# Loading and checking the mask in eight pieces through four places, with one flag and one branch instead of two, in a gated cross-attention and feed-forward block on eight cores

## The chip, the cores and the metric

The kernel runs on one Trainium2 chip, on all 8 of its cores. Each core computes one batch element of eight, with the same weights and mask, and the cores exchange nothing. The metric is the device time of the slowest core, in microseconds (us).

## What is computed

For each batch element, with x and the context c of 1024 rows by 512 features, the reference is (cut to what matters):

```python
x = x + tanh(g_xattn) * xattn(layernorm(x), c, c, mask)
x = x + tanh(g_ffn) * ffn(layernorm(x))

def xattn(q, k, v, mask):
    qp, kp, vp = relu(q @ Wq + bq), relu(k @ Wk + bk), relu(v @ Wv + bv)
    scores = relu(qp @ kp.T)
    return relu((scores / sqrt(512) + mask) @ vp)

def ffn(x):                      # weights int / 127, hidden width 1536
    return (silu(x @ Wg.T) * (x @ Wu.T)) @ Wd.T
```

There is no softmax, so scores @ vp is qp @ (kp.T @ vp) and the kernel never forms the 1024 x 1024 scores. The mask that is drawn is all zeros, and the integer weights lie within 127. The kernel doesn't take either for granted: it reads the whole mask (4 MB) and finds its largest absolute value, and does the same with the weights. For a mask that isn't zero, or weights that one pass doesn't hold exactly, it has other code.

## The kernel before, in words

All matmuls are 128x128 by 128x512 in a 32-bit format that keeps part of a number's bits, so operands are split into a "hi" and a "lo" part: ScalarE (ACT) writes hi with a copy, VectorE (DVE) subtracts to get lo, and TensorE (PE) runs three matmuls (hi x hi, hi x lo, lo x hi) for each product (`three_pass`, L706 to L708).

On PE the work of a core is one fixed order:

- keys and values of tiles 0 to 3, then `keys_values(4)` to `keys_values(7)` (24 matmuls each), mixed with `meet(t)` (12 matmuls each), which adds kp.T @ vp of tile t to the four `acc` banks of PSUM.
- after `meet(4)`: the flag of the mask is transposed (L763), then `turn(0, j)` transposes the normalised rows of x (L757), four transposes for each of four tiles, two tiles here and two behind `meet(5)`. Then `meet(6)`, `meet(7)` and `query(0, e)`, 48 matmuls.
- `If` the mask isn't zero, else `attention(False)`: `attend(0)` (48 matmuls, with `turn(1, j)` of the next rows inside it), `query(1, e)`, and `attend(1)` with `turn(2, j)` and the transposition of the second flag.
- `If` the weights need it, else `ffn(False)`: gate, up and down products, 136 us long, on the same engine.

A group of matmuls goes to one of four PSUM banks by its place in the list `ring`; the bank comes free when the group four places earlier has been read (`free_bank`). So in the ring of before `turn(0, 1)` waits until the keys of tile 7 have been staged, as the mask flag takes a place ahead of it.

On DVE, also in one fixed order: `keys_values(i)` adds the bias and writes `staged` (L491), and makes the lo parts (L496); `check_mask` (L502) reduces a piece of the mask to its largest absolute value. It stands behind tiles 1, 3, 4 and 5. `norm_scale` and `normalise` (L528 to L543) normalise x; `check_down` (L507) checks the down weights. On ACT `check_weights` (L407) squares and sums a 768 KB piece of the gate and up weights.

The transfers: SP's queue brings the attention's weights, context and biases. The mask follows in four transfers of 1 MB, all to one place, the upper half of `rows`, so each is issued when the one before has been checked; x follows in two halves. GpSimd (POOL) subtracts the lo part of Wq (L321) and issues the down weights (three of 1 MB, each behind a transfer of the mask) and, when all of x is there, the gate and up weights (eight of 768 KB).

The flag is made so: DVE reduces the maxima into a column (`largest`, L512), PE transposes it, DVE reduces the row and compares (`set_flag`, L516 and L518), and each engine loads the value and branches. As `If` stands first, the code for the general case lies directly behind the branch, and the code that runs is jumped to.

```python
pe.wait_ge(flag_set, 1)
with pe.If(pe.value_load(general[0][0:1, 0:1], min_val=0, max_val=1) == 1):
    attention(True)
with pe.Else():
    attention(False)
```

Of the kernel before, what the change touches and what calls it, by code (L numbers as in the profile page):

```python
# [18 lines left out]
def build(nc, x, ctx_t, mask_t, packed, w_q, w_k, w_v, b_k, b_v, wg_t, wu_t, wd_t, out):  # L19
    f32, f32r, i32, bf16 = mybir.dt.float32, mybir.dt.float32r, mybir.dt.int32, mybir.dt.bfloat16  # L20
    ALU = mybir.AluOpType
# [5 lines left out]
    P = 128  # L27
# [11 lines left out]
    MASK_LOADS = 4  # L39
    MASK_T = KT // MASK_LOADS  # L40
# [40 lines left out]
    with es:  # L81
# [53 lines left out]
        small = sb("small", [P, 5 + MASK_LOADS + WEIGHT_CHECKS + 5])  # L135
        tg, tg_ffn = small[:, 2:4], small[:, 4:5]
        mask_max = small[:, 5:5 + MASK_LOADS]
        weight_max = small[:, 5 + MASK_LOADS:5 + MASK_LOADS + WEIGHT_CHECKS]
        f0 = 5 + MASK_LOADS + WEIGHT_CHECKS
        top = [small[:, f0 + n:f0 + n + 1] for n in (0, 1)]  # L140
        general = [small[:, f0 + 2 + n:f0 + 3 + n].bitcast(i32) for n in (0, 1)]
# [12 lines left out]
        mask_loaded = sem("mask_loaded")  # L154
# [14 lines left out]
        flag_max, flag_set = sem("flag_max"), sem("flag_set")  # L169
# [54 lines left out]
        def mask_piece_used(u, t, j):  # L224

            return (acc_ready, acc_count(OUT_ROUND + u, j)) if t == KT - 1 else (mask_used, (u * (KT - 1) + t) * TILES + j + 1)
# [13 lines left out]
        def _(sp):  # L240
# [13 lines left out]
            for m in range(MASK_LOADS):  # L254
                if m:
                    sp.wait_ge(mask_checked, m)
                else:
                    sp.wait_ge(first_split, FIRST)
                sp.dma_start(mask_slot, mask_t[m * MASK_T * P:(m + 1) * MASK_T * P, :].rearrange("(t p) n -> p t n", p=P)) \
                    .then_inc(mask_loaded, 16)  # L260
                if m == 0:
                    for c in range(DC):
                        sp.wait_ge(wq_split, c + 1)
                        sp.dma_start(rows[:, c, :], x[c * P:(c + 1) * P, :]).then_inc(x_loaded[c], 16)
            sp.wait_ge(mask_checked, MASK_LOADS)
            for t in range(TILES, KT):
                sp.dma_start(rows[:, t, :], x[t * P:(t + 1) * P, :]).then_inc(x_loaded[t], 16)
# [14 lines left out]
            sp.wait_ge(flag_set, 1)  # L282
            with sp.If(sp.value_load(general[0][0:1, 0:1], min_val=0, max_val=1) == 1):
                mask_pieces()
                sp.wait_ge(mask_split, UNITS * KT * TILES)

            def store(b, j):
                t = b * TILES + j
                for h, cols in enumerate(result_parts(b, j)):
                    sp.wait_ge(acc_free, acc_count(FFN_ROUND + b, j) + h)  # L290
                    sp.dma_start(out[t * P:(t + 1) * P, cols], rows[:, t, cols]).then_inc(stored[t], 16)
# [13 lines left out]
            sp.wait_ge(flag_set, 2)  # L305
            with sp.If(sp.value_load(general[1][0:1, 0:1], min_val=0, max_val=1) == 1):
# [11 lines left out]
        def _(pool):  # L318
            for c in range(DC):
                pool.wait_ge(wq_hi_done, c + 1)  # L320
                pool.tensor_tensor(wq_lo[:, c, :], rows[:, c, :], wq_hi[:, c, :].bitcast(f32), ALU.subtract) \  # L321
                    .then_inc(wq_split, 1)
# [627 lines left out]
```

## Time and profile before

| | us |
|---|---|
| median of 3 runs | 275.78 (274.95 to 276.24) |
| the profiled execution, its own time | 277.85 |
| its span, first to last instruction of the slowest core (core 6) | 276.0 |
| spans of all eight cores | 267.0 to 276.0 |
| PE busy | 259.0 (94%) |
| DVE, ACT, POOL busy | 129.2, 94.7, 11.9 |
| bytes moved by DMA | 23.95 MB, mean 87 GB/s |

The profiled execution's own time is its span and 1.85 us around it, and lies 2.07 us above the median of the runs. Starts of an instruction in the profile are counted from the first instruction of its core. PE's matmuls overlap, so a row's duration of 390 ns stands for 227 ns from one start to the next at the full clock; an idle time in square brackets is that of the engine just ahead of the row, with what ended it.

### The profile page before, as it was taken

The numbers are of one execution on the slowest core, as the hardware profiler recorded it, in microseconds if no ns is written. First come the engines' busy times: TensorE is split into PE (matmuls) and PEld (weight loads), VectorE is DVE, ScalarE is ACT, GpSimd is POOL, SyncE is SP. The second block draws the span as 40 slices with busy tenths as digits, with TensorE's granted clock in tenths as the row PEclk, the third lists the DMA queues.
The fourth block names the chain that finished last, engine by engine and source line by source line (L and its number), as shares of the span: only waits on it lengthen the run. The fifth ranks groups of instructions, "written<-read, shape, count | busy, mean of one in ns | idle before, by whom it ended". The sixth has DMA issues, their size and how long they took to land.

```text
span 276.0 us, 2904 instructions; the slowest of 8 cores (267.0 to 276.0 us)
## 1 busy us (share of the span) xinstructions
PE 259.0 (94%) x1134; PEld 212.2 (77%) x1134; DVE 129.2 (47%) x211; ACT 94.7 (34%) x155; POOL 11.9 (4%) x19
## 2 busy tenths in 40 slices
PE   7499999989499969999989999999999999999995
PEld 5388888868388848888868888888888888888883
DVE  1463597294968464186445444222225322233234
ACT  2454321320143922959254432231212121222220
POOL 0001501001060000000000000000000000000000
PEclk9689999999979989999999999999999999999999
DMA  6989635873949930000000000000001200000004
GB/s 112 306 263 298 172 81 113 263 172 137 298 148 291 361 126 1 0 2 0 2 7 0 0 1 1 2 0 0 2 0 43 109 0 2 0 0 0 2 0 152
DMA packets 9510, 23.95 MB, mean 87 GB/s; under 512 B 784, under 2 KB 1168, under 8 KB 9488
## 3 DMA queue, kind: packets, MB, share of 16 engines
q1 hardware_dynamic: 6752, 14.23, 16.6%
q0 software_dynamic: 2736, 9.44, 12.0%
q8 instruction: 13, 0.21, 0.3%
q14 instruction: 9, 0.07, 0.1%
HBM read 21.56 MB, written 2.10 MB: 86 GB/s over the span
## 4 chain that ended last, share of the span: by engine, by line
PE 77%; DMA 12%; DVE 7%; ACT 1%; issue 1%; DVEq 0%; SPq 0%; ACTq 0%
PE bank L864 32%; DMA rows<-mask_t_dram 8%; PE acc L878 8%; PE acc L877 8%; PE acc L706 4%; PE acc L707 4%; PE acc L708 4%; DVE small L502 3%; DMA raw<-ctx_t_dram 3%; PE bank L708 3%; PE bank L707 3%; PE bank L706 3%; PE bank L757 2%; PE bank L805 1%; PE bank L808 1%
## 5 line engine op out<-in xcount | busy, mean ns | idle before, releaser
L672 DVE TENSOR_TENSOR staged<-bank,staged 128x512 f32<-128x512 f32 x24 | 16.6, 692 | 64.6 <-PE bank L864 62.2
L864 PE MATMUL bank<-turned,gate_up 128*128 128x512 f32 x192 | 45.5, 390 | 0.8 <-issue 0.8
L864 PE MATMUL bank<-shared,gate_up 128*128 128x512 f32 x192 | 45.1, 389 | 0.0
L864 PEld LDWEIGHTS bank<-turned,gate_up 128*128 128x128 f32 x192 | 36.0, 188 | 8.7 <-issue 1.2
L864 PEld LDWEIGHTS bank<-shared,gate_up 128*128 128x128 f32 x192 | 36.0, 188 | 7.5
L877 PE MATMUL acc<-ffn_down,value_hidden 128*128 128x512 f32 x96 | 37.7, 393 | 0.0
L878 PE MATMUL acc<-ffn_down,value_hidden 128*128 128x512 f32 x96 | 37.4, 390 | 0.0
L464 ACT ACTIVATE value_hidden<-staged 128x512 fp32r<-128x512 f32 x24 | 15.2, 632 | 46.6 <-DVE staged L672 46.6
L459 ACT ACTIVATE staged<-bank 128x512 f32<-128x512 f32 x24 | 14.4, 598 | 42.6 <-PE bank L864 42.6
L674 DVE TENSOR_TENSOR value_hidden<-staged,value_hidden 128x512 fp32r<-128x512 f32 x24 | 16.6, 692 | 19.5 <-ACT value_hidden L464 19.5
L878 PEld LDWEIGHTS acc<-ffn_down,value_hidden 128*128 128x128 f32 x96 | 18.0, 188 | 3.6
L877 PEld LDWEIGHTS acc<-ffn_down,value_hidden 128*128 128x128 f32 x96 | 18.0, 188 | 3.6
L706 PE MATMUL acc<-shared,key_query 128*128 128x512 f32 x32 | 13.6, 424 | 2.7 <-DVE key_query L479 2.7
L363 ACT ACTIVATE key_query<-staged 128x512 fp32r<-128x512 f32 x8 | 5.1, 632 | 29.3 <-DVE staged L491 23.0
L706 PE MATMUL acc<-value_hidden,key_query 128*128 128x512 f32 x32 | 13.4, 417 | 0.0
L706 PE MATMUL bank<-gate_up,shared 128*128 128x512 f32 x32 | 12.6, 392 | 0.8 <-DVE staged L491 0.8
L707 PE MATMUL acc<-shared,key_query 128*128 128x512 f32 x32 | 13.2, 412 | 0.0
L707 PE MATMUL acc<-value_hidden,key_query 128*128 128x512 f32 x32 | 13.1, 409 | 0.0
L708 PE MATMUL acc<-value_hidden,key_query 128*128 128x512 f32 x32 | 13.0, 408 | 0.0
L708 PE MATMUL acc<-shared,key_query 128*128 128x512 f32 x32 | 13.0, 407 | 0.0
L502 DVE TENSOR_REDUCE small<-rows 128x1 f32<-128x2048 int32 x4 | 9.1, 2283 | 8.2 <-DMA rows<-mask_t_dram 8.2
L708 PE MATMUL bank<-gate_up,shared 128*128 128x512 f32 x32 | 12.5, 389 | 0.0
(100 smaller groups left out, 374.1 us busy)
## 6 DMA issues: line engine op xcount, KB each, us to landing
rows<-mask_t_dram SPq DMA_DIRECT2D x4, 1024.0 KB, 8.8
ffn_down<-wd_t_dram POOLq DMA_DIRECT2D x3, 1024.0 KB, 8.1
gate_up<-wu_t_dram POOLq DMA_DIRECT2D x4, 768.0 KB, 13.1
gate_up<-wg_t_dram POOLq DMA_DIRECT2D x4, 768.0 KB, 13.9
rows<-x_dram SPq DMA_DIRECT2D x8, 256.0 KB, 4.8
out_dram<-rows SPq DMA_DIRECT2D x7, 256.0 KB, 2.1
rows<-w_k_dram SPq DMA_DIRECT2D x2, 512.0 KB, 8.4
raw<-ctx_t_dram SPq DMA_DIRECT2D x2, 512.0 KB, 10.1
```

What stands on the lines that cost most here:

```text
L459: nc.scalar.activation(staged[:, n % BANKS, :], bank[place["g", b, c] % BANKS][:, :], ACT.Silu, scale=DEQUANT).then_inc(silu_done, 1)
L464: nc.scalar.activation(hid_hi[:, n % HID_SLOTS, :], staged[:, n % BANKS, :], copy).then_inc(hid_hi_done, 1)
L502: nc.vector.tensor_reduce(mask_max[:, m:m + 1], mask_slot.bitcast(i32), AX.XY, ALU.max, apply_absolute_value=True).then_inc(mask_checked, 1)
L672: nc.vector.tensor_tensor(s, bank[place["u", b, c] % BANKS][:, :], s, ALU.mult).then_inc(hid_full, 1)
L674: nc.vector.tensor_tensor(hid_lo[:, n % HID_SLOTS, :], s, hid_hi[:, n % HID_SLOTS, :].bitcast(f32), ALU.subtract).then_inc(split_done, 2)
L706: mm(dst, lh, rh, start=first, stop=False)
L707: mm(dst, lh, rl, start=False, stop=False)
L708: return mm(dst, ll, rh, start=False, stop=final)
L757: last = nc.tensor.transpose(dst[:, c * P:(c + 1) * P], raw[:, j, c * P:(c + 1) * P], identity[:, :])
L864: last = mm(dst[:, :], left, right, start=(i == 0 and not large), stop=(i == len(terms) - 1))
L877: mm(acc[j][:, :], hid_hi[:, n % HID_SLOTS, cols], ffn_down[:, c, :], start=(c == 0 and not large), stop=False)
L878: last = mm(acc[j][:, :], hid_lo[:, n % HID_SLOTS, cols], ffn_down[:, c, :], start=False, stop=(c == HC - 1))
```

## The change

- The mask is loaded in eight pieces of 512 KB (128 rows of it each) to four places, two in `raw` and two in `rows`, and the first four are issued as soon as the context's and Wq's parts have been taken from there. Piece m + 4 is issued when piece m has been checked. DVE checks two pieces at a time, behind tiles 3, 4, 5 and 6.
- The first half of x goes to the upper half of `rows` (helper `row(t)`), so it is issued ahead of the mask instead of behind its first transfer.
- Wq's lo part is made on DVE, between those of the context, instead of on POOL.
- POOL issues the two EARLY gate and up pieces first, then the three of down (each behind a check of the mask), then the other six, with no wait for x.
- The two flags are one, made by four small instructions on DVE (`flag_column`) when the mask, the down weights and all eight pieces of gate and up have been checked, behind the lo parts of `turn(1, 3)`; `check_weights` stands earlier on ACT for it. The flag's transposition on PE stands between `turn(1, 3)` and `scores(0, 2)`, where `scores(u, e)` is a quarter of what `attend(u)` was.
- There is one branch, behind `scores(0, 3)`, and the test is turned round: `attention(False)` and `ffn(False)` lie directly behind it.

```diff
-    ring = kv_order + [("mask flag",)] + [("z", 0, j) for j in range(TILES)] + [("q", 0, e) for e in range(DC)]
-    ring += [("z", 1, j) for j in range(TILES)] + [("q", 1, e) for e in range(DC)]
-    ring += [("z", 2, j) for j in range(TILES)] + [("weight flag",)]
+    ring = kv_order + [("z", 0, j) for j in range(TILES)] + [("q", 0, e) for e in range(DC)]
+    ring += [("z", 1, j) for j in range(TILES)] + [("flag",)] + [("q", 1, e) for e in range(DC)]
+    ring += [("z", 2, j) for j in range(TILES)]
...
-        mask_slot = rows[:, TILES:KT, :].rearrange("p (t u) n -> p t (u n)", t=MASK_T)
+        mask_slots = [t[:, n:n + 2, :].rearrange("p u n -> p (u n)") for t in (raw, rows) for n in (0, 2)]
...
+        def row(t):
+            return rows[:, (t + TILES) % KT, :]
...
+            sp.wait_ge(first_split, FIRST)
+            for t in range(TILES):
+                sp.dma_start(row(t), x[t * P:(t + 1) * P, :]).then_inc(x_loaded[t], 16)
+            for m in range(KT):
+                if m >= MASK_SLOTS:
+                    sp.wait_ge(mask_checked, m - MASK_SLOTS + 1)
+                elif m < 2:
+                    sp.wait_ge(ctx1_split, 2 * m + 2)
+                else:
+                    sp.wait_ge(wq_split, 2 * m - 2)
+                sp.dma_start(mask_slots[m % MASK_SLOTS], mask_t[m * P:(m + 1) * P, :]).then_inc(mask_loaded[m % MASK_SLOTS], 16)
+            sp.wait_ge(mask_checked, KT)
...
+            for i, n in enumerate(gate_up_order):
+                if i < len(EARLY):
+                    pool.wait_ge(mask_checked, 2)
+                    pool.wait_ge(group_ready, ready_count(("v", TILES - 1)))
+                else:
+                    pool.wait_ge(group_ready, ready_count(("v", KT - 1)))
...
+                if i == len(EARLY) - 1:
+                    for m in range(DOWN_LOADS):
+                        pool.wait_ge(mask_checked, KT - DOWN_LOADS + 1 + m)
...
             for e in range(DC):
                 query(0, e)
-                if e < 2:
-                    check_weights(e)
+                check_weights(3 + e)
+            z_part(1, 0)
+            z_part(1, 1)
+            check_weights(7)
+            z_part(1, 2)
+            z_part(1, 3)
...
+            def flag_column():
+                dve.wait_ge(mask_checked, KT)
+                dve.wait_ge(down_squared, 1)
+                dve.wait_ge(weight_checked, 2 * DC)
+                nc.vector.tensor_reduce(mask_top, mask_max, AX.X, ALU.max).then_inc(tops_ready, 1)
+                nc.vector.tensor_reduce(weight_top, weight_max, AX.X, ALU.max).then_inc(tops_ready, 1)
+                dve.wait_ge(tops_ready, 2)
+                nc.vector.tensor_scalar(mask_top, mask_top, 0.0, None, ALU.is_gt).then_inc(tops_ready, 1)
+                dve.wait_ge(tops_ready, 3)
+                dve.wait_ge(flags_cleared, 1)
+                nc.vector.scalar_tensor_tensor(out=flags[:, 0:1], in0=weight_top, scalar=EXACT * EXACT, in1=mask_top,
+                                               op0=ALU.is_ge, op1=ALU.max).then_inc(flag_max, 1)
...
-            turn_flags(0, ("mask flag",))
             turn(0, 0)
             turn(0, 1)
...
+            scores(0, 0)
+            turn(1, 0)
+            turn(1, 1)
+            scores(0, 1)
+            turn(1, 2)
+            turn(1, 3)
+            turn_flags()
+            scores(0, 2)
+            scores(0, 3)
...
+            pe.wait_ge(flag_set, 1)
+            with pe.If(pe.value_load(general[0:1, 0:1], min_val=0, max_val=1) == 0):
+                attention(False)
+                ffn(False)
+            with pe.Else():
+                attention(True)
+                ffn(True)
```

The order of the instructions on PE behind `query(0, 3)`, before (`query_w` is Wq, `shared` holds kp.T @ vp, `key_query` the projected queries; the first three rows are the last product of the query):

```order
L706 MATMUL bank<-turned,query_w 128x512
L707 MATMUL bank<-turned,query_w 128x512
L708 MATMUL bank<-turned,query_w 128x512
L846 TENSOR_LOAD small [waits flag_set]
L846 ISA x2
L846 COMPARE_AND_BRANCH
L706 MATMUL acc<-shared,key_query 128x512 [waits acc_free,split_done]
```

Of the change, on PE, the place of the flag between `turn(1, 3)` and `scores(0, 2)`:

```order
L767 MATMUL bank<-const,raw 128x128 [waits z_ready,staged_q]
L767 MATMUL bank<-const,raw 128x128 x3
L773 MATMUL bank<-const,flags 128x128 [waits flag_max,split_done]
L716 MATMUL acc<-shared,key_query 128x512 [waits split_done]
L717 MATMUL acc<-shared,key_query 128x512
L718 MATMUL acc<-shared,key_query 128x512
```

Before, the branch stood between the query and its first use, and the row behind it was reached by a jump. Now the branch stands behind 24 further matmuls (`scores(0, 2)` and `scores(0, 3)`), and the flag's transposition stands ahead of these and waits for `flag_max`.

On DVE at the same place, of the change:

```order
L479 TENSOR_TENSOR key_query<-staged,key_query 128x512 [waits hi_done]
L626 TENSOR_TENSOR small<-small 128x3 [waits down_checked]
L479 TENSOR_TENSOR turned<-bank,turned 128x4x128 [waits hi_done] x4
L515 TENSOR_REDUCE small<-small 128x1 [waits weight_checked,down_squared,mask_checked]
L516 TENSOR_REDUCE small<-small 128x1
L518 TENSOR_SCALAR small<-small 128x1 [waits tops_ready]
L521 SCALAR_TENSOR_TENSOR flags<-small 128x1 [waits flags_cleared,tops_ready]
L527 TENSOR_REDUCE small<-bank 1x1 [waits group_ready]
```

Here the four lo parts of `turn(1, j)` (`turned<-bank`) come first and the column of the flag (L515 to L521) behind them; before, a flag's one reduction stood ahead of the lo parts of its turn.

## Rows read from the trace of the kernel before

**Rows 1.** Spans and granted clock, the shortest core and the longest.

```profile
core 4: 267.0 us, clock 0.994
...
core 6: 276.0 us, clock 0.974
```

**Rows 2.** PE in time, core 6: start, duration, engine, line, operation, [idle before, releaser].

```profile
34.98 0.39 PE L706 MATMUL bank<-gate_up,shared 128*128 128x512 f32 x1
...
60.44 0.50 PE L706 MATMUL bank<-gate_up,shared 128*128 128x512 f32 x1 [0.82 <-DVE staged L491]
...
76.15 0.66 PE L757 MATMUL bank<-const,raw 128*128 128x128 f32 x4 [3.65 <-DVE staged L491]
...
80.99 1.04 PE L757 MATMUL bank<-const,raw 128*128 128x128 f32 x8
...
87.33 0.39 PE L706 MATMUL bank<-turned,query_w 128*128 128x512 f32 x1
...
97.98 0.39 PE L708 MATMUL bank<-turned,query_w 128*128 128x512 f32 x1
...
101.05 0.66 PE L706 MATMUL acc<-shared,key_query 128*128 128x512 f32 x1 [2.68 <-DVE key_query L479]
...
105.47 1.03 PE L757 MATMUL bank<-const,raw 128*128 128x128 f32 x8
...
140.05 7.53 PE L864 MATMUL bank<-turned,gate_up 128*128 128x512 f32 x32 [0.79 <-issue]
```

**Rows 3.** Stretches of core 6: length, five engines busy, PE's clock, DMA share, GB/s.

```profile
60.00:72.40 12.40, 11.85 (x53) 9.49 (x53) 8.37 (x14) 2.43 (x5) 0.74 (x1) 1.00 0.71 206
...
77.00:81.00 4.00, 4.00 (x13) 3.08 (x12) 2.67 (x6) 1.33 (x3) 3.98 (x8) 0.57 0.31 95
...
81.00:98.00 17.00, 17.00 (x81) 14.20 (x79) 10.59 (x22) 10.01 (x17) 0.28 (x1) 1.00 1.06 335
...
101.00:105.00 4.00, 3.95 (x10) 3.13 (x11) 3.97 (x3) 0.00 (x0) 0.00 (x0) 0.57 0.01 4
```

**Rows 4.** DVE in time, core 6: a mask check and what follows it.

```profile
66.08 2.29 DVE L502 TENSOR_REDUCE small<-rows 128x1 f32<-128x2048 int32 x1 [3.64 <-DMA rows<-mask_t_dram]
...
68.47 0.17 DVE L539 RECIPROCAL moments<-moments 128x4 f32<-128x4 f32 x1
...
68.67 1.92 DVE L543 TENSOR_SCALAR raw<-rows,moments 128x512 f32<-128x512 f32 x4
...
75.42 1.28 DVE L491 TENSOR_TENSOR staged<-bank,bias_kv 128x512 f32<-128x512 f32 x2
...
82.25 1.29 DVE L479 TENSOR_TENSOR turned<-bank,turned 128x512 fp32r<-128x512 f32 x2 [2.55 <-ACT turned L367]
```

**Rows 5.** The page, DMA issues of the mask: count, KB each, median us to landing.

```profile
rows<-mask_t_dram SPq DMA_DIRECT2D x4, 1024.0 KB, 8.8
```

**Rows 6.** Two gaps of PE on cores 0 and 7, with a stretch around each.

```profile
73.18 1.11 PE L757 MATMUL bank<-const,raw 128*128 128x128 f32 x4 [2.67 <-DVE staged L491]
...
72.40:81.00 8.60, 7.82 (x35) 6.64 (x36) 6.08 (x14) 3.23 (x6) 4.26 (x8) 0.80 0.88 305
...
74.07 0.66 PE L757 MATMUL bank<-const,raw 128*128 128x128 f32 x4 [2.41 <-DVE staged L491]
...
72.40:81.00 8.60, 6.93 (x37) 5.88 (x38) 7.43 (x15) 3.23 (x6) 4.26 (x8) 1.00 0.77 276
```

**Rows 7.** Branch instructions: PE's first (cores 6, 0), PE's second, DVE's first.

```profile
L846 PEldq COMPARE_BRANCH  x1: 5823/5823/5823, 95.0 to 95.0; - x1
...
L846 PEldq COMPARE_BRANCH  x1: 3847/3847/3847, 91.8 to 91.8; - x1
...
L908 PEldq COMPARE_BRANCH  x1: 3583/3583/3583, 136.3 to 136.3; - x1
...
L637 DVEq COMPARE_BRANCH  x1: 72/72/72, 105.8 to 105.8; - x1
```

**Rows 8.** ACT in time, core 6: one check of a gate or up piece.

```profile
91.56 1.47 ACT L407 ACTIVATE bias_kv<-gate_up 128x1536 bf16<-128x1536 f32 x1
```

More of the change, by code:

```diff
@@ L134, in build @@
         flags = sb("flags", [P, P])
[L135 removed]
+        small = sb("small", [P, 5 + KT + WEIGHT_CHECKS + 5])
         tg, tg_ffn = small[:, 2:4], small[:, 4:5]
[L137 to L141, printed above, removed]
+        mask_max = small[:, 5:5 + KT]
+        weight_max = small[:, 5 + KT:5 + KT + WEIGHT_CHECKS]
+        f0 = 5 + KT + WEIGHT_CHECKS
+        mask_top, weight_top, top = (small[:, f0 + n:f0 + n + 1] for n in range(3))
+        general = small[:, f0 + 3:f0 + 4].bitcast(i32)
         eps = small[:, f0 + 4:f0 + 5]
@@ L416, in _ @@
             square_root(1)
+            check_weights(2)
             for e in range(DC):
@@ L604, in _ @@
                 normalise(1, j)
-            for e in range(DC):
-                query(0, e)
-            check_down(1)
-            check_down(2)
+            for n in range(DOWN_LOADS):
+                query(0, n)
+                check_down(n)
+            query(0, 3)
             dve.wait_ge(down_checked, DOWN_LOADS)
@@ L611, in _ @@
                                     ALU.mult).then_inc(down_squared, 1)
+            for j in range(TILES):
+                z_part(1, j)
+            flag_column()
+            set_flag()
             def attention(masked):
-                for j in range(TILES):
-                    z_part(1, j)
                 if masked:
@@ new lines, in scores @@
+            def scores(u, e):
+                pe.wait_ge(split_done, ready_count(("q", u, e)))
+                for j in range(TILES):
+                    if e == 0:
+                        pe.wait_ge(acc_free, acc_count(OUT_ROUND + u - 1, TILES - 1 if u == 0 else j))
+                    cols = slice(j * P, (j + 1) * P)
+                    last = three_pass(acc[j][:, :], qp_hi[:, e, cols], qp_lo[:, e, cols], kv_hi[:, e, :], kv_lo[:, e, :],
+                                      e == 0, e == DC - 1)
+                    if e == DC - 1:
+                        last.then_inc(acc_ready, 1)
@@ new lines, in masked_values @@
+            def masked_values(u):
+                for t in range(KT):
+                    for j in range(TILES):
+                        pe.wait_ge(mask_split, piece_count(u, t, j))
+                        mm(acc[j][:, :], mask_hi, vp_hi[:, t, :], start=False, stop=False, skip_group_check=True)
+                        mm(acc[j][:, :], mask_hi, vp_lo[:, t, :], start=False, stop=False, skip_group_check=True)
+                        mm(acc[j][:, :], mask_lo, vp_hi[:, t, :], start=False, stop=t == KT - 1, skip_group_check=True) \
+                            .then_inc(mask_used, 1)
@@ L842, in attention @@
                     query(1, e)
-                attend(1, masked)
-            pe.wait_ge(flag_set, 1)
-            with pe.If(pe.value_load(general[0][0:1, 0:1], min_val=0, max_val=1) == 1):
-                attention(True)
-            with pe.Else():
-                attention(False)
+                scores(1, 0)
+                turn(2, 0)
+                turn(2, 1)
+                scores(1, 1)
+                turn(2, 2)
+                turn(2, 3)
+                scores(1, 2)
+                scores(1, 3)
+                if masked:
+                    masked_values(1)
             def gate_up_group(b, c, large):
```

196 lines of the change are left out of this document (71 added, 125 removed).

## The prediction

> **What bounds the kernel now.** The spans come first [rows 1]: the cores do the same work, yet lie between 267.0 and 276.0 us, and the longest has the lower mean clock, 0.974 against 0.994. PE is busy 94% of the time on the page, and in the chain of waits nearly every piece from the feed-forward part on is PE. That part starts on core 6 at 140.05 [rows 2] and takes the other 136 us, and the change leaves it alone. So I read PE up to 140.05 and ask what it loses.
>
> A matmul starts every 0.227 us at the full clock: from 87.33 to 97.98 there are 47 steps [rows 2]. Four transposes of a tile cost 0.44: in rows of eight, 80.99 to 81.86. Now count. From 34.98 to the end of the query at 98.21 (97.98 and one step) PE runs 240 matmuls and four tiles of transposes, 54.4 + 1.7 = 56.1 us, and takes 63.2: it loses 7.1. From 98.21 to 101.05 it does nothing: 2.8. From 101.05 to 140.05 it runs 144 matmuls, eight tiles and a flag, 32.6 + 3.5 + 0.1 = 36.2, and takes 39.0: it loses 2.8. In all 12.7 us.
>
> The rows say where. The gap ahead of 60.44 and the one ahead of 76.15 are both put down to DVE's `staged` [rows 2], and DVE was late because it stood in front of a transfer of the mask: the check at 66.08 had waited 3.64 for it, and the staging that frees the bank for `turn(0, 1)` came at 75.42 [rows 4]. After the second gap and after the one ahead of 101.05 the clock granted is 0.57 [rows 3], mostly the 1.2 GHz level; until 98 it is 1.00, that of 2.4. The first 12 matmuls behind 101.05 take 4.42 us up to 105.47, against 2.72 at the full clock: 1.7 lost to the clock each time. The gap ahead of 101.05 is named after a DVE row, but the branch instruction of PE itself lasts 5.82 us, 95.0 to 100.8, on core 6 and 3.85 on core 0; the second branch lasts 3.58, while DVE's first takes 0.07 [rows 7]. The branch is issued some 3 us before PE has finished what is queued, so 3.58 shows as 0.79 idle ahead of 140.05 and 5.82 as 2.68 [rows 2, 7]. The long one lies where DMA moves 335 GB/s [rows 3].
>
> **The change, part by part.**
>
> *Mask.* The 4 MB are the same. A 1 MB piece took 8.8 us from issue to landing [rows 5], and only one could be under way, so DVE met it. Now four are, and pieces 6 and 7 are issued when checks 2 and 3 end. Rebuilding DVE's order with the durations of rows 4 (half of 2.29 for a check of 1024 columns, 1.15 each), I get checks 2 and 3 over at 53.0, and checks 6 and 7 at 64.3: 11 us for 512 KB, where 1 MB needed 8.8. DVE then stages tile 7 by 70.0, some 5 us earlier, ahead of `turn(0, 2)`, which now is the first to need it, at 74. The 7.1 us go. Their bounds: all of it, or, if a gap of the size of the first (0.98 from start to start) stays, 6.1. I take 7.1.
>
> *Wq's lo parts* cost DVE four more operations of 0.6 us (half of 1.29 [rows 4]) between 20 and 29 us, before it has tile 0 to stage, and take as much from POOL. I put them at nothing; a late Wq on one core could push tile 0 by 1 us.
>
> *The branch.* It now stands behind 24 matmuls that don't need it, and the code that runs follows it. DVE sets the flag some 7 us before PE gets there. What a branch on PE costs that isn't taken no row shows: between 0.07 (DVE's [rows 7]) and 3.58, of which 3 us are hidden, so 0 to 0.8 on the path. I take 0: the row nearest to a branch that doesn't jump is the short one, and anything under 3 us is hidden by what PE has queued. The 2.84 go, with the 1.7 of slow clock behind it, and the 1.07 left at 140.05 (2.8 less 1.7).
>
> The Trainium skill (Runtime: NRT & Kernel Launch, Instruction fetch mechanics) says that a taken branch to code outside the prefetched window waits for a DMA fetch of it; by that rule a branch that falls through costs nothing, and the rows on PE, 3.6 to 5.8 us, agree with it. The Trainium skill (Advanced Engine Details and Errata, Control Flow Timing) puts a compare-and-branch at about 108 ns; were that all, there would be nothing to win at either gap, the sum would be −3.1 and the time 272.7. DVE's 0.07 is near that figure and PE's rows are not, so on PE the rows decide.
>
> *The new wait.* The flag's transposition on PE stands right behind `turn(1, 3)` and waits for a column that DVE makes only after the lo part of that same tile. Nothing PE does can cover it: 24 matmuls of scores are queued behind it. The same link in the trace: transposes end at 81.86, and the lo parts on DVE at 83.54 [rows 2, 4], 1.7 us. Then three dependent small steps of 0.20 (68.47 to 68.67 [rows 4]), 0.6. PE stands for 2.3 us, from 98.3 to 100.6. From above: ACT must have made all eight weight checks of 1.47 [rows 8] by then, the last directly between the turn's two pairs. I have it end at 97.4, 0.6 ahead of its need. If x's second half or a weight lands 2 to 3 us late, the wait is 4 to 5. I take 2.3.
>
> *The clock after it.* A gap of 2.67 on core 0 leaves the stretch at 0.80, one of 2.41 on core 7 leaves it at 1.00 [rows 6]. 2.3 is nearer to the second, but the wait comes on all eight cores and the slowest counts, so I take the fall, 1.7, with 0 as the other bound.
>
> *Order of the weights.* POOL issues the EARLY pieces at about 43 instead of 77, the down pieces from 61 to 67 and the other six from 67. About 8.2 MB are then open, and at 335 GB/s [rows 3] the last lands at 91.5. The last check needs it at 96.
>
> *Sum*, from the profiled execution's 277.85: −7.1 − 2.8 − 1.7 − 1.1 + 2.3 + 1.7 = −8.7, so 269.15, and a span of 267.3. The median of the runs lies 2.07 below that execution: 267.1.
>
> **Rivals.**
>
> 1. *The clock holds.* As forecast, without the 1.7: 265.4. For it: the 2.41 on core 7. Against it: the eight draws. 0.20.
> 2. *The flag waits longer.* ACT or a weight is 2 to 4 us late, and the wait is 4 to 6, with the fall of the clock: 268.8 to 270.8. For it: ACT has no idle time from 80 to 97 in my order, and all that it has lies ahead of the flag. 0.23.
> 3. *It doesn't do what it says.* DVE still meets the mask (512 KB that take as long as 1 MB and start later than I think), or the branch still fetches. Half of the 7.1 stays, or 0.8: 267.9 to 270.7. The Trainium skill (DMA: Bandwidth & Descriptors, Bandwidth) advises batches of 1 MiB or more. By it the smaller pieces are the poorer ones; no run here shows a mask piece of 512 KB yet. 0.10.
> 4. *Slower.* The one flag holds PE until the last gate or up piece has landed. Before, the second flag stood 27 us later. The place is `check_weights(7)` on ACT. PE then starts again 3.7 us after the landing (1.47 of check, 1.7 less what the pair before has done, 0.6). A loss begins when the wait passes 2.3 + 8.7 = 11 us, so when the last piece lands after 105.6. At the 206 GB/s of the stretch from 60 to 72.4 [rows 3] 8.2 MB from 67 on land at 106.8, and the time is 277; I name 278. Against it: in that stretch the DMA share is 0.71 and the queues ran dry, while with work in them they gave 335. 0.04.
>
> **How the numbers follow.** The forecast has 0.40 (266 to 268.5), the rivals 0.20, 0.23, 0.10 and 0.04; 0.03 is for losses elsewhere that go too (PE starts on core 6 with 10 us of waiting). The range reaches from 264.8, just below rival 1, to 270.8, the end of rival 2. A measurement of this kernel tells a difference of about 0.5% (1.4 us) from none. Faster takes all but rival 4 and a little of 3: 0.93; same 0.04; slower 0.03.
>
> **What would show it.** On PE, no gap to DVE's `staged` near 60 and 72; the query ends near 91 on core 6; a gap of 2.3 ahead of the flag's transposition, with a clock below 1 in the 4 us behind it on the slowest core; a branch of well under 3 us and no idle time at it; the feed-forward part starts at 131.4 instead of 140.05. DVE's check rows show no wait for the mask's transfers behind tile 4. Wrong would be: a wait for `staged` that stays, a flag wait over 4 us, a branch of 3 us or more with idle time, or spans that still spread over 9 us.

## The result, and the profile after

Measured in turn on one chip, the kernel before took 275.94 us (median of 16 runs) and the changed one 273.04 (16 runs, 270.86 to 275.30). The ratio is 0.9883, with a 95% interval of 0.9854 to 0.9911: 1.2% faster. The direction is as forecast. The gain is 2.9 us where 8.7 were forecast, and 273.04 lies above the range (264.8 to 270.8) and 5.9 above the 267.1 of the prediction. The profiled execution of the changed kernel took 271.83, with a span of 270.0 on core 3. In a few executions, of the kernel before as of others, the cores of one die are granted a clock of 0.81 to 0.89 and take 285 to 303 us; the ratios leave these out, with others over 1.5% above the fastest, and so are not always the quotient of the medians beside them.

The cores of the changed kernel, each with its span and its mean clock, against those of [rows 1]:

```profile
core 0: 265.9 us, clock 0.994
core 1: 269.6 us, clock 0.978
core 2: 266.9 us, clock 0.987
core 3: 270.0 us, clock 0.981
core 4: 267.6 us, clock 0.985
core 5: 269.5 us, clock 0.978
core 6: 269.6 us, clock 0.981
core 7: 267.2 us, clock 0.985
```

The spread is 4.1 us where it was 9 (a spread that stays over 9 was a sign of being wrong), yet even the shortest core is only 1 us below the shortest of before. Something that all cores pay has been added. Three stretches of core 3, in the columns of [rows 3]:

```profile
16.00:96.00 80.00, 80.00 (x367) 66.48 (x366) 60.05 (x95) 37.94 (x62) 6.71 (x11) 1.00 0.76 230
100.00:106.00 6.00, 4.88 (x12) 3.91 (x13) 1.32 (x7) 0.00 (x0) 0.00 (x0) 0.50 0.00 1
106.00:137.00 31.00, 31.00 (x145) 25.76 (x144) 15.93 (x30) 14.30 (x23) 0.00 (x0) 0.99 0.00 1
```

From 16 to 96 us PE is never idle, at the full clock: both gaps to `staged` of [rows 2] and the gap at the first branch are gone, on all eight cores. All that core 3 loses there lies between 97 and 106. PE in time, core 3:

```profile
78.92 0.39 PE L716 MATMUL bank<-turned,query_w 128*128 128x512 f32 x1
...
96.14 1.04 PE L767 MATMUL bank<-const,raw 128*128 128x128 f32 x8
101.12 0.45 PE L773 MATMUL bank<-const,flags 128*128 128x128 f32 x1 [3.95 <-DVE flags L521]
101.22 0.78 PE L716 MATMUL acc<-shared,key_query 128*128 128x512 f32 x1
101.79 0.63 PE L717 MATMUL acc<-shared,key_query 128*128 128x512 f32 x1
102.22 0.63 PE L718 MATMUL acc<-shared,key_query 128*128 128x512 f32 x1
...
132.90 1.30 PE L883 MATMUL bank<-turned,gate_up 128*128 128x512 f32 x5
```

The first matmul of the query starts at 78.92 instead of 87.33, and the feed-forward part at 132.90 instead of 140.05; 1.4 us of either is that core 3 enters this stretch earlier than core 6 of before did. In front of the flag's transposition PE stands for 3.95 us, and behind it a matmul starts every 0.43 us (101.79 to 102.22) instead of every 0.227: the clock is at 1.2 GHz. DVE on core 3, first its last mask check, then what leads to the flag:

```profile
61.82 2.34 DVE L502 TENSOR_REDUCE small<-rows 128x1 f32<-128x1024 int32 x2
...
83.94 2.48 DVE L617 TENSOR_TENSOR shared<-acc,shared 128x512 fp32r<-128x512 f32 x4 [6.04 <-ACT shared L422]
...
96.77 0.68 DVE L479 TENSOR_TENSOR key_query<-staged,key_query 128x512 fp32r<-128x512 f32 x1
97.37 0.15 DVE L626 TENSOR_TENSOR small<-small 128x3 f32<-128x3 f32 x1
97.44 1.28 DVE L479 TENSOR_TENSOR turned<-bank,turned 128x512 fp32r<-128x512 f32 x2
99.16 1.29 DVE L479 TENSOR_TENSOR turned<-bank,turned 128x512 fp32r<-128x512 f32 x2 [0.44 <-ACT turned L365]
100.37 0.15 DVE L515 TENSOR_REDUCE small<-small 128x1 f32<-128x8 f32 x1
...
100.81 0.16 DVE L521 SCALAR_TENSOR_TENSOR flags<-small 128x1 f32<-128x1 f32 x1
```

The mask no longer holds DVE anywhere: checks 6 and 7 are over at 64.16 (forecast: 64.3). But the lo parts of the last turned tile end at 100.37, some 3.4 us behind PE's turn, where 1.7 was forecast, since DVE is late, and it is late because ACT was. ACT on core 3 and, in the last line, the same row on core 0:

```profile
81.85 1.49 ACT L407 ACTIVATE bias_kv<-gate_up 128x1536 bf16<-128x1536 f32 x1 [3.61 <-DMA gate_up<-wg_t_dram]
83.24 0.19 ACT L407 ACTIVATION_READ_ACCUMULATOR bias_kv<-gate_up 128x1 f32 x1
83.33 2.04 ACT L422 ACTIVATE shared<-acc 128x512 fp32r<-128x512 f32 x4
...
79.68 1.49 ACT L407 ACTIVATE bias_kv<-gate_up 128x1536 bf16<-128x1536 f32 x1 [1.26 <-DMA gate_up<-wg_t_dram]
```

The third weight check (`check_weights(2)`) stands on ACT ahead of the four copies that DVE needs for `shared`, and waits 3.61 us for a gate piece; on core 0 it waits 1.26. The flag wait follows it on all eight cores. Where the check waits 1.0 to 1.3 us (cores 2, 7 and 0) the flag waits 2.18 or 2.19; with 1.8, 1.9, 2.1, 3.0 and 3.6 us at the check (cores 5, 4, 1, 6 and 3) it waits 2.83, 3.06, 3.32, 3.54 and 3.95. The piece in question was issued at 65.2 on core 3, the first of six that are then on their way together, and landed at 81.8. The page's transfers (KB each, median us to landing), beside [rows 5]:

```profile
gate_up<-wg_t_dram POOLq DMA_DIRECT2D x4, 768.0 KB, 19.8
...
raw<-mask_t_dram SPq DMA_DIRECT2D x4, 512.0 KB, 5.5
rows<-mask_t_dram SPq DMA_DIRECT2D x4, 512.0 KB, 5.7
```

Last, the branch and the end. The branch instructions of PE on core 3 (ns, first and last start), then the stores of the output, issue and landing, on core 3 of the changed kernel:

```profile
L927 PEldq COMPARE_BRANCH  x2: 88/1990/3891, 104.8 to 261.3; - x2
...
L289 SPq DMA_DIRECT2D out_dram<-rows x9: 332/332/1294, 205.0 to 266.5; - x9
...
DMA to landing us min/median/max: 2.1/2.1/3.5
```

The same of the kernel before, core 6:

```profile
L291 SPq DMA_DIRECT2D out_dram<-rows x9: 332/332/439, 212.3 to 273.8; - x9
...
DMA to landing us min/median/max: 1.8/2.0/2.1
```

The branch that is not taken lasts 0.088 us. The row of 3.89 us at 261.3 is the jump over the general case, which now stands at the end of PE's program. At that time the last stores are issued: the last takes 1.29 us to issue, not 0.44, and one lands after 3.5 us, where none took over 2.1. On the eight cores the longest issue is 1.2 to 1.7 us and the latest landing 3.5 to 4.4, against 0.43 to 0.44 and 2.1 before. From the start of the feed-forward part to the end of the span all cores of before took 135.93 to 136.07 us; now they take 137.08 to 137.85.

**A measure used below.** From the first matmul of `keys_values(4)` (34.98 on core 6 of before, 33.57 on core 3 after) to the start of the feed-forward part, a core of the changed kernel needs 92.64 us if nothing is lost (all eight cores of one experiment below show it to 0.01). I call this *the middle* and the stretch behind it *the end*:

| | middle, 8 cores | end, 8 cores |
|---|---|---|
| before | 97.2 to 106.3 | 135.9 to 136.1 |
| after | 94.9 to 99.3 | 137.1 to 137.9 |
| forecast for after, slowest core | 96.4 | 135.9 |

### The profile page after: what moved, and what is told of

It is laid out like the page before. It is cut to its first block, busy times and chain, and to the rows that moved or that the text cites. A ratio compares the mean times of both kernels' runs of the same rounds, so it can differ in the third digit from the quotient of the medians.

```text
span 270.0 us, 2900 instructions; the slowest of 8 cores (265.9 to 270.0 us)
## 1 busy us (share of the span) xinstructions
PE 257.0 (95%) x1133; PEld 211.6 (78%) x1133; DVE 131.7 (49%) x219; ACT 95.4 (35%) x155; POOL 6.9 (3%) x15
## 4 chain that ended last, share of the span: by engine, by line
PE 75%; DMA 9%; DVE 6%; ACT 6%; issue 2%; POOL 0%; SPq 0%; ACTq 0%
PE bank L883 32%; PE acc L896 8%; PE acc L897 8%; DMA gate_up<-wg_t_dram 6%; PE bank L716 3%; PE bank L718 3%; PE bank L717 3%; PE acc L716 3%; DMA raw<-ctx_t_dram 3%; PE acc L718 3%; PE acc L717 3%; ACT bias_kv L407 3%; DVE small L502 3%; PE bank L815 1%; PE bank L767 1%
## 5 line engine op out<-in xcount | busy, mean ns | idle before, releaser
L716 PE MATMUL acc<-shared,key_query 128*128 128x512 f32 x32 | 13.9, 434 | 0.0
L718 PE MATMUL acc<-shared,key_query 128*128 128x512 f32 x32 | 13.5, 421 | 0.0
L717 PE MATMUL acc<-shared,key_query 128*128 128x512 f32 x32 | 13.4, 420 | 0.0
L407 ACT ACTIVATE bias_kv<-gate_up 128x1536 bf16<-128x1536 f32 x8 | 11.8, 1474 | 3.7 <-DMA gate_up<-wg_t_dram 3.6
L716 PE MATMUL acc<-value_hidden,key_query 128*128 128x512 f32 x32 | 12.6, 395 | 0.0
L718 PE MATMUL acc<-value_hidden,key_query 128*128 128x512 f32 x32 | 12.5, 390 | 0.0
L717 PE MATMUL acc<-value_hidden,key_query 128*128 128x512 f32 x32 | 12.5, 389 | 0.0
```

Of the source, the lines that this page charges most:

```text
L407: nc.scalar.activation(squares, gate_up_piece(n)[1].bitcast(f32), ACT.Square, accum_out=weight_max[:, DOWN_LOADS + i:DOWN_LOADS + i + 1]). ...
L716: mm(dst, lh, rh, start=first, stop=False)
L717: mm(dst, lh, rl, start=False, stop=False)
L718: return mm(dst, ll, rh, start=False, stop=final)
```

## The experiments

Kernels that ran together share a chip and the runs of before on it: its median was 277.99 us for the first group (e1 to e4), 276.18 for the second (e5 to e8) and 277.48 for the third (e9 to e12). So ratios are compared, not times.

**e1: the kernel before, once more** (no edit). It asks how far one profiled execution can carry a sum.

> The kernel before, unchanged, for the spans of its eight cores in many executions. Theory A (my forecast went wrong because I took all losses of one long execution off the median): the slowest core's span of a usual execution lies near 273.9, and most executions have a slowest core whose two late gaps and slow stretches are smaller than those of the profiled one (12.7 us of loss), so nearer 10.5 to 11. Rival: every execution's slowest core loses the same 12.7 us and the difference to the median lies around the program; then the profile of this run shows 12.5 to 13 us of loss before the feed-forward part on its slowest core.

Measured: 277.18, ratio 0.9989 (0.9957 to 1.0021). Its profiled execution took 275.22, 1.96 *below* the median of its runs; the one that the prediction used lay 2.07 above its own. Core 7 is the slowest, and it loses 9.5 us in the middle, not 12.7. Two sums made in the same way: 277.85 − 12.7 + 4.0 = 269.15 and 275.22 − 9.5 + 4.0 = 269.7. They agree without any shift. The 9.5 lies far from the 12.5 to 13 of the rival, which falls, and also below the 10.5 to 11 of the theory. What differs between two executions of before is mostly how much they lose in these gaps, and the change takes just that away.

**e2: the flag's transposition one chunk later** (changed kernel, one line moved on PE).

```
             turn(1, 3)
-            turn_flags()
             scores(0, 2)
+            turn_flags()
             scores(0, 3)
```

> The changed kernel with one edit on PE: the flag's transposition stands behind scores(0, 2) instead of ahead of it. Theory: the wait of 2.2 to 4 us ahead of the flag's transposition, and the slow clock behind it (1.5 to 2.7 us on seven of eight cores), are the price of that one place; with 12 matmuls (2.7 us) of cover the wait falls to 0 to 1.2 us and the clock stays: 3.5 to 4.5 us less than the changed kernel (268.5 to 269.5), ratio to before 0.973 to 0.977. Rival: the branch, now only 2.7 us behind the flag, takes the wait over: then less than 1.5 us is won and the idle time stands ahead of the query's first matmul.

Measured: 269.20, ratio 0.9699 (0.9655 to 0.9742). The gap ahead of the flag is 0 to 1.72 us, a little more than expected, the clock from 100 to 106 us is 1.00 on all eight cores, and the middle takes 92.7 to 95.9. The wait and the clock behind it are the largest loss of the changed kernel.

**e3: DVE's branch turned round** (changed kernel; the test is `== 1`, the general case comes first, so DVE jumps at the branch and not at its end).

```
-            with dve.If(dve.value_load(general[0:1, 0:1], min_val=0, max_val=1) == 0):
-                attention(False)
-                ffn(False)
-            with dve.Else():
+            with dve.If(dve.value_load(general[0:1, 0:1], min_val=0, max_val=1) == 1):
                 attention(True)
                 ffn(True)
+            with dve.Else():
+                attention(False)
+                ffn(False)
```

> The changed kernel with one edit on DVE: the branch is turned round on this engine alone, so that it jumps over the general case at 103 us, where it has 5 us to wait anyway, instead of at its very end. Theory: the 3.4 us between DVE's last operation and its drain at the end are a fetch behind that jump; they fall to about 0.9 as before, and the end comes 1.2 us earlier on every core: 271.8. Rival: the end was later because the stores landed later; then nothing changes (273.0).

Measured: 273.10, ratio 0.9843 (0.9806 to 0.9880). The end still takes 137.0 to 137.9, and on core 3 the last store still takes 1.41 us to issue. So DVE's jump is not what makes the end longer; this theory fell. On cores 6 and 7 the last store is issued in 0.43 and 0.46 us and the end still takes 137.2 and 137.6, so the long issue isn't what the end needs to be late; the late landing (3.4 us or more) is there on all eight.

**e4: e2 and e3 together.**

> Both edits. If they are independent the gains add: 4.7 to 5.7 us less than the changed kernel, 267.3 to 268.3, ratio to before 0.969 to 0.973.

Measured: 268.88, ratio 0.9695 (0.9645 to 0.9745), the same as e2: there was no gain of e3 to add, and the 267.3 to 268.3 expected were missed. The end takes 137.3 to 138.0.

**e5: the changed kernel, once more**, on the second chip.

> The changed kernel, unchanged, as the mark for the other three on the same chip. All theories: 272.5 to 274; a flag wait of 2.2 to 4 us, 137.0 to 138.0 us from the start of the feed-forward part to the end.

Measured: 271.99, ratio 0.9860 (0.9818 to 0.9901). Flag waits of 2.19 to 3.32 us, the middle 95.0 to 98.8, the end 137.4 to 137.9.

**e6: PE's branch turned round as well** (e4 and the edit of e3 on `pe.If`). PE jumps in the middle, and no jump is left at its end.

> The changed kernel with the flag's transposition behind scores(0, 2), and the branch turned round on DVE and on PE, so that no engine jumps at the end. Theory (the longer end comes from PE's jump over the general case behind its last matmul: it fetches instructions through the DMA engines that the last stores use): the end from the start of the feed-forward part falls from 137.0 to 138.0 back to 136.0, the last store is issued in 0.44 us and lands in 1.8 to 2.1; against that PE's branch now lasts 3.3 to 3.6 us in the middle, of which 0.5 to 0.9 shows as idle; in all 0.3 to 1 us less than the kernel with both edits before (268.9). Rival (the stores are later because the rows of x lie at other places, or because of SP's own longer jump): the end stays at 137 to 138 and the time rises by the 0.5 to 0.9 of the branch.

Measured: 269.85, ratio 0.9776 (0.9737 to 0.9815). The page's slowest core (2), its stores, and PE behind the branch:

```profile
L289 SPq DMA_DIRECT2D out_dram<-rows x9: 332/332/429, 204.4 to 265.9; - x9
...
106.98 0.47 PE L716 MATMUL bank<-turned,query_w 128*128 128x512 f32 x1 [2.10 <-issue]
```

The end takes 135.87 to 136.05 on all eight cores, as before the change, and the last store is issued in 0.43 us: the longer end goes with PE's jump standing there. The last five stores land after 1.8 to 2.3 us on all cores. But PE stands for 2.10 to 2.56 us at the branch, more than expected: the jump takes 3.3 to 3.8 us and the flag is set too late for the queued matmuls to hide it, so the whole is slower than e4, where 0.3 to 1 us less was expected.

**e7: the flag later, and the third weight check behind the copies** (e4 and this edit on ACT; a piece of the loop is left out).

```
             square_root(1)
-            check_weights(2)
             for e in range(DC):
...
+            check_weights(2)
             act.wait_ge(consts_ready, 2)
```

> The changed kernel with the flag's transposition behind scores(0, 2), DVE's branch turned round, and ACT's third check of a weight piece behind the four hi parts of kp.T @ vp instead of ahead of them. Theory (the flag waits longer than its 2.2 us where ACT stands 1 to 3.6 us for the first gate piece, ahead of work that DVE and PE need): that piece has landed when ACT now comes to it, so no wait for a weight over 0.5 us, and no gap ahead of the flag on any core: 267.5 to 268.3, 0.6 to 1.4 us less than with the two edits alone. Rival (the chain of DVE with the three checks of down between the queries sets the flag's time): the gap ahead of the flag stays at 0.5 to 1.7 us on four cores or more.

Measured: 267.05 (266.44 to 267.33), ratio 0.9673 (0.9635 to 0.9711). PE has no gap at all in the middle, which takes 92.63 or 92.64 us on every core. The spans lie between 263.1 and 265.3, and the profiled execution, 267.21, is 0.2 from the median: with the losses gone, this one execution tells the median. Its end takes 137.0 to 137.8. The intervals of e4 and e7 overlap, so what the later check adds is shown by the middle (92.6 to 94.4 in e4) and not by the ratio.

**e8: one place for the mask, of 512 KB** (changed kernel, `MASK_SLOTS = 1`).

> The changed kernel with the mask through one place of 512 KB instead of four, so that a piece is issued only when the one before has been checked. Theory (the early gaps of PE came from DVE standing in front of a mask transfer): DVE waits 2.5 to 5 us at each of the eight checks but the first, PE's gaps to the staging come back and are larger than before the change, 5 to 15 us in all: 278 to 290. Rival (the early gaps went because the two flags and the order of checks moved, not because four pieces are under way): within 1 us of the changed kernel.

Measured: 284.98, ratio 1.0320 (1.0267 to 1.0374), slower than before. DVE and PE on core 0:

```profile
54.62 1.22 DVE L502 TENSOR_REDUCE small<-raw 128x1 f32<-128x1024 int32 x1 [5.15 <-DMA raw<-mask_t_dram]
...
76.94 1.22 DVE L502 TENSOR_REDUCE small<-raw 128x1 f32<-128x1024 int32 x1 [5.53 <-DMA raw<-mask_t_dram]
...
79.10 1.94 PE L767 MATMUL bank<-const,raw 128*128 128x128 f32 x8 [10.99 <-DVE raw L553]
```

DVE waits for five of the eight pieces on this core, and PE for 11 us. As the checks come in pairs, the second of each pair waits 3.3 to 5.5 us for a piece that is issued only when the first has been checked, and PE's gap is to the rows (`raw`) that DVE normalises behind them. So with the flags and the order of checks as in the changed kernel, the gaps are back when one piece is under way, and the rival falls. Two things aren't shown: what pieces of 512 KB through one place would do with the checks spread as before, and whether the number of pieces or the bytes under way count, as no run has several pieces of 1 MB.

**e9: the third weight check later, alone** (changed kernel with the edit of e7 on ACT only). It tells whether the late weight sets the length of the flag wait.

> The changed kernel with one edit on ACT: the third check of a weight piece stands behind the hi parts of kp.T @ vp. The flag stays where the change put it. Theory (of the flag's wait 2.2 us lie in the order itself, since the column is made behind the lo part of the tile that is transposed last, and the rest is the first gate piece that lands late): the wait ahead of the flag's transposition is 2.1 to 2.4 us on all eight cores, the slow clock behind it stays on most, and the time is 270.3 to 271.5 (ratio to before 0.978 to 0.984). Rival (ACT's eight checks are the longer chain, wherever they stand): waits stay between 2.2 and 4 us and the time at 272 to 273.

Measured: 272.46, ratio 0.9816 (0.9777 to 0.9856). The flag's row on cores 3 and 7:

```profile
101.55 0.30 PE L773 MATMUL bank<-const,flags 128*128 128x128 f32 x1 [2.19 <-DVE flags L521]
...
100.82 0.30 PE L773 MATMUL bank<-const,flags 128*128 128x128 f32 x1 [3.21 <-DVE flags L521]
```

Seven cores wait 2.18 or 2.19 us, where after has 2.18 to 3.95: the chain behind the turn is 2.2 long (forecast 2.3), and the rest of the wait came from the check. The middle takes at most 96.61 us, where 96.42 was forecast for it. On core 7 ACT still waited for the third and the fourth piece (0.41 and 0.50 us at the checks of 82.90 and 86.22). For the wait the theory holds on seven cores, and the clock stays low behind it on five. The time, 272.46, lies where the rival had it (272 to 273), and the ratio where the theory had it. The whole gains little: the interval reaches over that of e5, so the difference in time itself is not shown.

**e10: the gap filled** (changed kernel; ten matmuls whose result nobody reads stand ahead of the flag wait).

```
                 dst = free_bank(("flag",))
+                for _ in range(10):
+                    mm(dst[:, :], wq_hi[:, 0, 0:P], wq_hi[:, 0, :], start=True, stop=True)
                 pe.wait_ge(flag_max, 1)
```

> The changed kernel with ten matmuls of no use (2.3 us) ahead of the flag's wait on PE, into the bank that the transposition then overwrites; they add nothing to the output. They fill the wait without doing any of its work, so the flag comes no earlier. Theory (part of the wait's price is the slow clock behind it): the idle time falls to 0 to 1.7 us, the clock stays at 1.00 behind it on most cores, and the time is 1 to 2 us less than the changed kernel (270.3 to 271.5). Rival (the clock falls for another reason, or costs nothing on the slowest core): no change, or longer by what the ten take beyond the wait.

Measured: 271.26, ratio 0.9795 (0.9763 to 0.9828). Core 3, the ten matmuls and the flag, then the stretch behind them:

```profile
99.58 2.60 PE L773 MATMUL bank<-query_w 128*128 128x512 f32 x10 [1.05 <-DVE turned L479]
102.42 0.33 PE L775 MATMUL bank<-const,flags 128*128 128x128 f32 x1 [0.24 <-DVE flags L521]
...
100.00:106.00 6.00, 5.76 (x26) 4.42 (x25) 2.28 (x9) 1.01 (x3) 0.00 (x0) 1.00 0.01 1
```

The wait is paid as work, and the clock stays at 1.00 on all eight cores in that stretch. The slowest middle is 96.7 instead of 99.3 (98.8 in e5). So the clock was a loss of its own, on top of the wait. That rests on the clock and the middle; the intervals of e10 and e5 touch.

**e11: two places for the mask** (changed kernel, `MASK_SLOTS = 2`).

> The changed kernel with the mask through two places of 512 KB instead of four: 1 MB under way, as much as in the kernel before, but the next piece is issued as soon as half of it is checked. Theory (one piece of 512 KB needs about 5.5 us, and two tiles' work of DVE lie between two pairs of checks): waits of 0 to 2 us on DVE that the staging's slack takes up, time within 1 us of the changed kernel. Rival (four places are needed): DVE waits over 3 us at a pair, PE's gaps to the staging come back, 275 to 279.

Measured: 275.29, ratio 0.9934 (0.9907 to 0.9961). Core 0, DVE's last check and the gap that follows on PE:

```profile
69.06 1.22 DVE L502 TENSOR_REDUCE small<-raw 128x1 f32<-128x1024 int32 x1 [4.20 <-DMA raw<-mask_t_dram]
...
71.22 0.94 PE L767 MATMUL bank<-const,raw 128*128 128x128 f32 x6 [1.59 <-DVE raw L553]
```

Four cores have a gap of 1.3 to 1.6 us at `turn(0, j)` again, and three (one of them among the four) wait 0.6 to 4.0 us ahead of the scores. Flag waits reach 4.5. The theory (within 1 us) falls. By the ratios, two places cost 1.4 to 2.1 us against four (0.9883 and 0.9860).

**e12: the end shared** (e7; the last 32 matmuls of PE, which both cases run, stand behind the If and Else; the general case does its extra ones for these chunks ahead of them).

```
             with pe.Else():
                 attention(True)
                 ffn(True)
+            ffn_end()
```

> The kernel of the flag behind scores(0, 2), DVE's branch turned round and the later check, with the last 32 matmuls of PE behind the If and the Else instead of in both, so that PE's jump comes 7 us before its end, ahead of the last stores. Theory (the end is longer because what PE's jump fetches passes the DMA engines together with the last stores): the last store is issued in 0.44 us again and the end falls from 137.0 to 137.9 to 136.0 to 136.6, with 0 to 0.8 us idle on PE at the jump; time 0.5 to 1.3 us less than that kernel (267.05): 265.7 to 266.6. Rival (the jump costs in the middle what it costs at the end, as where PE jumped at the flag): 266.8 to 268.

Measured: 266.13 (lowest 265.66), ratio 0.9597 (0.9566 to 0.9629), the fastest version: 4% under the kernel before. The page's slowest core (5), its branch instructions and its stores:

```profile
L936 PEldq COMPARE_BRANCH  x2: 88/1793/3498, 103.2 to 249.2; - x2
...
L289 SPq DMA_DIRECT2D out_dram<-rows x9: 332/332/432, 200.1 to 261.6; - x9
...
DMA to landing us min/median/max: 1.8/2.1/2.2
```

The jump of 3.5 us is still there, at 249.2, with PE's queue full and SP idle: PE shows no gap from 240 to 260, and the last stores are as quick as before the change. The end takes 135.8 to 136.5 and the time is in the range expected.

## Why the prediction was wrong, point by point

**What held.** The 7.1 us of the two early gaps and their clock go, with nothing late in their place (PE full from 16 to 96). The checks end at 64.16 for a forecast of 64.3. That it takes several places, with the checks in pairs, is shown by e8 and e11. The branch costs 0.088 us and no idle time; the 2.84, and the 1.07 at the second branch, go. The Trainium skill (Runtime: NRT & Kernel Launch, Instruction fetch mechanics) has the stall at a taken branch to code outside the prefetched window; the rows of 0.088 us (not taken) and 3.3 to 4.3 (taken, after, e6 and e12) agree. The Trainium skill (DMA: Bandwidth & Descriptors, Bandwidth) advises batches of 1 MiB or more; here four pieces of 512 KB under way leave PE no gap where one of 1 MB cost it 7.1 us, so the size of a piece didn't decide; it was only with one place, in e8, that the kernel of small pieces was slower than before (ratio 1.032). Wq's lo parts at nothing: no gap of PE answers to them.

**Step 1 that failed: the shift to the median.** The sum gave 269.15 for the profiled execution, and the prediction then took 2.07 off as that execution lay so far above its median. As far as two profiled executions show, it lay there because it lost more in the gaps (12.7 us; e1's loses 9.5), and the sum had already taken all those losses away. The same excess was subtracted twice. e1's execution, which lay 1.96 under its median, gives 269.7 by the same sum. That is 2.1 of the 5.9 us. It isn't enough by itself: with 2.07 added to it the range ends at 272.9, and 273.04 still lies above. Another 1.2 is that the profiled execution of after is a quick one: 271.83, against 273.04.

**Step 2: the new wait, 2.3.** The length of the chain was right: 2.2 on most cores in e9. Mis-sized was what the slowest of eight cores adds, 1.65 us. The prediction asked when the last weight piece lands (91.5, and 90.8 to 93.2 is what the trace has) and whether the last check is served, but not when the first of the six lands, which ACT meets ahead of the copies for `shared`. The first gate piece came 1.0 to 3.6 us late before `check_weights(2)`, and everything on DVE up to the flag was late with it: 3.95 on core 3. The prediction placed this danger (rival 2) at x's second half or a weight, gave it 4 to 6 us and a chance of 0.23. It should have been the forecast: it needs one late core of eight. Its price, 268.8 to 270.8, carries the same shift; with the 2.07 put back it is 270.9 to 272.9, where after's 273.04 lies just above and e5's 271.99 inside.

**Step 3: the clock after it, 1.7.** That it falls held on seven of eight cores; for the slowest the size was 1.0 too small. Two cores whose stretches differ in little else, 0 and 3, need from the flag to the feed-forward part 29.2 us (99.48 to 128.63) and 31.8 (101.12 to 132.90): 2.6 us. Beyond 92.64 and its wait, the middle of core 0 loses 0.1 us, that of five cores 1.5 to 1.8, as forecast, and that of cores 6 and 3, with the longest waits, 2.6 and 2.7. The 32 cores of after, e3, e5 and e9 fall into the same three groups: 0.1 to 0.2 on six, 1.5 to 1.8 on twenty, 2.4 to 2.9 on six. The last six had waits of 3.3 us or more, but a wait of 3.96 (core 3 of e3) lies in the middle group. e10 shows that without the gap the clock doesn't fall.

**Step 4: a term that was missing.** The prediction said that the feed-forward part takes 136 us and that the change leaves it alone. The part is left alone, but to put its code behind the branch moves the jump to its end. There it meets the last stores: the end is 1.1 to 1.9 us longer. e3 clears DVE's jump, e6 and e12 convict PE's. The issue and the landing of the stores are slower beside it (1.29 against 0.44 us, 3.5 against 2.1). The view of DMA on core 3, from 262 us on, has these queues beside that of the stores (packets, MB, share of 16 engines):

```profile
q8 instruction: 2, 0.03, 0.8%
q14 instruction: 2, 0.02, 0.3%
```

In the same view of core 6 of before there are none. The packets of q14 are gone in e3 and e7, where DVE jumps early, and the end stays long; those of q8 are gone from the last stores in e6 and e12, where it is short. The trace of e6 shows the same away from any jump. While PE runs straight on, q8 carries a packet about every 29 us, and on every core of e6 one falls into the fourth store of the output, 1.0 to 2.0 us after its issue. That store lands after 3.9 to 4.4 us on seven cores and 2.5 on core 3. In the changed kernel no packet falls there, and the same store lands after 2.1 to 2.2 on all eight. Core 0 of e6 from 204.3 to 208.3 us, then of the changed kernel from 202.7 to 206.7:

```profile
q8 instruction: 1, 0.02, 2.3%
out_dram<-rows SPq DMA_DIRECT2D x1, 256.0 KB, 3.9
...
out_dram<-rows SPq DMA_DIRECT2D x1, 256.0 KB, 2.1
```

In the three traces where no packet of q8 meets a store (before, e1 and e12) all 216 stores land within 2.3 us; in each of the others the latest takes 4.3 to 5.2. So what delays a store goes with the fetch of PE's instructions, jump or not, and the jump puts such fetches among the last stores. Why one small packet costs a store 1.8 us stays open.

Together, from execution to execution (269.15 forecast, 271.83 measured): the middle starts 1.4 us earlier, the wait is 1.65 longer, the clock costs 1.0 more, the rest of the middle 0.25, the end takes 1.2 more. That makes 2.7; with 2.07 and 1.2 it is the 5.9.

Rival 1 (the clock holds) and rival 4 (the flag holds PE for 11 us) did not come; rival 3 neither, as the mask no longer holds DVE and the branch fetches nothing.

**Where the expected gain went**, then: not off the path, but into a new wait with a slow clock behind it (e2, e7, e9, e10), and a jump at the end (e6, e12). What remains open is why core 7 of e9 kept the clock through a gap of 3.21 us, and core 4 of e5 through one of 2.81.

## What to carry to other kernels

A profiled execution stands above or below its median for a reason. If the sum removes that reason, the sum is the forecast, and no shift is applied to it; a second execution of the kernel before, or its other cores, show how much of a loss is chance.

A flag that an engine makes for itself through others belongs at least one chunk of independent work behind what it is made from (here the 12 matmuls of e7, 2.7 us, for a chain of 2.2), and no work that waits for a late transfer belongs ahead of that chain; with eight cores the latest of eight transfers counts.

To put the likely case directly behind a branch doesn't do away with the jump, it moves it to the end of the body. Work that both cases share, placed behind them, hides it (e12), and keeps what it fetches away from the last stores.

## What the runs showed of the hardware

A fetch of instructions for PE can cost a transfer of another engine's queue: a store of 256 KB with such a packet on its way lands after 3.9 to 4.4 us on seven cores of e6, and after 2.1 where there is none. PE's jump brings such fetches; at the end of the changed kernel that costs 1.1 to 1.9 us at the stores of SP, while PE itself has no idle time at the jump of e12.

The same idle time has two outcomes for the clock. A gap of 2.18 us (core 0, after) was followed by 1.00 in the stretch from 100 to 106, one of 2.19 (core 2) by 0.77; in e9, 2.19 by 1.00 on cores 1 and 6 and by 0.72 on core 3, and 3.21 by 1.00 on core 7. So [rows 6], where 2.41 was spared and 2.67 was not, showed no boundary between the two.
